# Relative-score stores cut to what is read, zeroing done once, and tail work moved into the next head

## The diff under test

Four things. Columns of `prevh` left of `max(0, 1408 - 128 i)`, which no load reads, are neither computed nor stored. The zero region of `bmath` is written once per matrix before the first head instead of once per head. The passes left at the end of a head (and, with them, those at the end of a group) are no longer drained there; they run ahead of strips 4 and 8 of the next head's first loop. The transposes of v come after the first loop and the issue of the first three skewed loads instead of ahead of the loop.

```diff
+            for p in range(2):
+                for i8 in range(8):
+                    EM("sync", "dma_start",
+                       out=AP(bmat_h[p].tensor, i8 * 128 * WS + 512,
+                              [[WS, 128], [1, 1024]]),
+                       in_=zero_bf[:],
...
+            BZA = [s_bz[0].n, s_bz[1].n]
...
-                    (transposes of v and their copies to vaug_sb; now after issue_rel(2))
...
                     for i in range(NT):
                         psl = i % 2
+                        cstart = max(0, 1408 - i * 128)
+                        if pending_trav and i in (4, 8):
+                            pending_trav.pop(0)()
                         for u in range(2):
+                            if u == 0 and cstart >= 1024:
+                                continue
...
+                                cs2 = max(cstart, 512)
                                 EM("vector", "tensor_copy",
-                                   prev_sb[:, psl * 1536 + 512: psl * 1536 + 1024],
-                                   pool_banks[bk][:],
+                                   prev_sb[:, psl * 1536 + cs2: psl * 1536 + 1024],
+                                   pool_banks[bk][:, cs2 - 512: 512],
...
-                        EM("scalar", "add", prev_sb[:, psl * 1536: psl * 1536 + 512],
-                           zero_bf[:, 0:512], plast_sb[:, i:i + 1],
-                           waits=[(s_dve, dvv)], incs=[(s_act, 1)])
+                        if cstart < 512:
+                            EM("scalar", "add",
+                               prev_sb[:, psl * 1536 + cstart: psl * 1536 + 512],
+                               zero_bf[:, 0:512 - cstart], plast_sb[:, i:i + 1],
+                               waits=[(s_dve, dvv)], incs=[(s_act, 1)])
                         EM("sync", "dma_start",
-                           out=AP(PRV.tensor, i * 128 * WS, [[WS, 128], [1, 1536]]),
-                           in_=prev_sb[:, psl * 1536:(psl + 1) * 1536],
+                           out=AP(PRV.tensor, i * 128 * WS + cstart,
+                                  [[WS, 128], [1, 1536 - cstart]]),
+                           in_=prev_sb[:, psl * 1536 + cstart:(psl + 1) * 1536],
...
-                    for i in range(8):
-                        EM("sync", "dma_start",
-                           out=AP(BM.tensor, i * 128 * WS + 512, [[WS, 128], [1, 1024]]),
-                           in_=zero_bf[:],
-                           waits=([(s_pe, bm_free[hpar]), (s_dve, MS_D)] if i == 0 else []),
-                           incs=[(s_bz[hpar], 16)])
...
-                    while pending_trav:
-                        pending_trav.pop(0)()
...
+            while pending_trav:
+                pending_trav.pop(0)()
             while pending_fin:
                 pending_fin.pop(0)[1]()
```

More of the change, by code:

```diff
@@ L247, in build @@
             PG_D = s_pg.n
+            for p in range(2):
[4 more added lines that the diff above has]
+                       in_=zero_bf[:],
+                       waits=([(s_dve, MS_D)] if (p == 0 and i8 == 0) else []),
+                       incs=[(s_bz[p], 16)])
+            BZA = [s_bz[0].n, s_bz[1].n]
             pool_banks = ps_s
@@ L371, in vT @@
                         return qkv_sb[pa:pb, 4 * T + qbase + a: 4 * T + qbase + b]
[L373 to L389, removed]
                     prv_w_val = [0, 0]
@@ L400, in build @@
                                start=True, stop=True,
-                               waits=[(s_act, bg[0]), (s_const, CONST_D),
-                                      (s_dve, bg[1])],
+                               waits=[(s_act, bg[0]), (s_act, QKV_ACT),
+                                      (s_const, CONST_D), (s_dve, bg[1])],
                                incs=[(s_pe, 1)])
@@ L408, in build @@
                                 plast_dve[0] = s_dve.n
-                                pool_state[bk][1] = s_dve.n
-                            if u == 0:
+                                cs2 = max(cstart, 512)
                                 EM("vector", "tensor_copy",
-                                   prev_sb[:, psl * 1536 + 512: psl * 1536 + 1024],
-                                   pool_banks[bk][:],
+                                   prev_sb[:, psl * 1536 + cs2: psl * 1536 + 1024],
+                                   pool_banks[bk][:, cs2 - 512: 512],
                                    waits=[(s_pe, pv), (s_prv[hpar * 2 + psl], prv_w_val[psl])],
@@ L438, in build @@
                     PREV_D1 = s_prv[hpar * 2 + 1].n
-                    for i in range(8):
-                        EM("sync", "dma_start",
-                           out=AP(BM.tensor, i * 128 * WS + 512, [[WS, 128], [1, 1024]]),
-                           in_=zero_bf[:],
-                           waits=([(s_pe, bm_free[hpar]), (s_dve, MS_D)] if i == 0 else []),
-                           incs=[(s_bz[hpar], 16)])
-                    BZ_D = s_bz[hpar].n
                     strip_exp_act = [0] * NT
@@ L467, in build @@
                     issue_rel(2)
+                    for q4 in range(4):
+                        for j in range(4):
+                            st = q4 * 4 + j
+                            EM("tensor", "transpose", ps_t[:, q4 * 256 + j * 64: q4 * 256 + (j + 1) * 64],
+                               vT(poff, poff + 64, st * 128, (st + 1) * 128),
+                               eye64_sb[poff:poff + 64, :],
+                               waits=([(s_act, max(QKV_ACT, ps_t_guard[0])),
+                                       (s_dve, ps_t_guard_d[0])] if j == 0 else []),
+                               incs=([(s_pe, 1)] if j == 3 else []))
+                        pv = s_pe.n
+                        EM("scalar", "copy",
+                           AP(vh, (hpar * 16 + q4 * 4) * 66, [[2 * 16 * 66, 128], [66, 4], [1, 64]]),
+                           ps_t[:, q4 * 256:(q4 + 1) * 256],
+                           waits=[(s_pe, max(pv, vaug_guard[hpar])), (s_dve, MS_D2)],
+                           incs=[(s_act, 1)])
+                        ps_t_guard[0] = s_act.n
+                    VAUG_ACT = s_act.n
                     for i in range(NT):
@@ L534, in build @@
                            in_=att_sb[:, att_base + s_lo: att_base + t0 + 128],
-                           waits=[(s_act, expv), (s_bz[hpar], BZ_D)],
+                           waits=[(s_act, expv), (s_bz[hpar], BZA[hpar]),
+                                  (s_pe, bm_free[hpar])],
                            incs=[(s_bw[hpar * 4 + ssl], 16)])
@@ L602, in trav_closure @@
                             att_tr_done[ssl] = s_pe.n
+                            vaug_guard[hpar] = s_pe.n
                         pending_trav.append(trav_closure)
@@ L623, in build @@
                                    transpose=True,
-                                   waits=bww + [(s_pe, bt_guard[rt])],
+                                   waits=bww + [(s_pe, bt_guard[rt]),
+                                                (s_bz[hpar], BZA[hpar])],
                                    incs=[(s_bt[rt], 16)])
@@ L679, in build @@
                             pending_fin.append((gstrip + 4, fin_closure))
-                    while pending_trav:
-                        pending_trav.pop(0)()
-                    vaug_guard[hpar] = s_pe.n
-                    bm_free[hpar] = s_pe.n
                     prev_free[hpar] = max(s_rr[hpar * 4 + q].n for q in range(4))
+            while pending_trav:
+                pending_trav.pop(0)()
             while pending_fin:
```

## The computation

```python
def attn(x, w_attn, w_proj, embk, embv):       # x: [8, 2048, 1024], here after layernorm
    qkv = x @ w_attn
    q, k, v = split into 16 heads of 64
    rel = jnp.tril(idx[:, None] - idx[None, :])
    rk = embk[rel]                             # embk has 1024 rows, the index is clamped
    rv = embv[rel]
    att = einsum('bhtd,bhsd->bhts', q, k) / 8 + einsum('bhtd,tsd->bhts', q, rk)
    att = softmax(where(causal, att, -inf))
    y = einsum('bhts,bhsd->bhtd', att, v) + einsum('bhts,tsd->bhtd', att, rv)
    return y @ w_proj

x = x + attn(layernorm(x), ...)
x = x + ffn(layernorm(x), ...)                 # router, 8 experts 1024 -> 2048 -> 1024, top one
```

## The kernel as it stood

| | before |
|---|---|
| median of 3 runs | 5501.06 us |
| lowest and highest run | 5210.35, 5506.47 us |
| the profiled execution's own time | 5203.31 us |
| its span | 5201.8 us |
| busy PE / DVE / ACT | 68% / 27% / 27% |
| PE busy, granted clock, 1500 to 2000 us | 290.26 of 500 us, 0.59 |
| PE busy, granted clock, 3000 to 5200 us | 1825.38 of 2200 us, 0.92 |
| DMA busy share, 1500 to 2000 us | 0.47 |

### Profiler output for the unedited kernel

How to read it: one execution, slowest core, us unless ns; L and a number is a source line. 1 busy time by engine, 2 the same in 40 slices (tenths; PEclk the granted TensorE clock), 3 DMA queues, 4 the chain that set the end, 5 groups by cost and what they waited for, 6 DMA issues and landing times.

```text
span 5201.8 us, 49590 instructions; the slowest of 8 cores (5166.7 to 5201.8 us)
## 1 busy us (share of the span) xinstructions
PE 3516.5 (68%) x15943; PEld 1570.3 (30%) x16129; DVE 1385.6 (27%) x2494; ACT 1381.2 (27%) x2338; POOL 213.5 (4%) x373
## 2 busy tenths in 40 slices
PE   0555557555575566566655621899999999999992
PEld 0222223222231222222222311344444444444440
DVE  1144343444442444424443321010110110011011
ACT  4423333333323332333233123112112112212210
POOL 1000000000001000000000000000000000000002
PEclk9855557555566555575555765899999999999995
DMA  4355543554445444524455321321303023030303
GB/s 100 85 125 138 141 136 85 152 140 136 143 93 136 139 133 125 153 92 129 131 150 140 115 90 37 60 44 21 65 1 65 15 51 55 11 65 1 65 1 125
DMA packets 471545, 479.92 MB, mean 92 GB/s; under 512 B 304208, under 2 KB 341088, under 8 KB 471288
## 3 DMA queue, kind: packets, MB, share of 16 engines
q1 hardware_dynamic: 389120, 322.03, 21.1%
q0 software_dynamic: 45312, 76.06, 8.9%
q10 hardware_dynamic: 36864, 78.66, 6.0%
HBM read 264.16 MB, written 221.25 MB: 93 GB/s over the span
## 4 chain that ended last, share of the span: by engine, by line
PE 54%; DMA 16%; DVE 11%; issue 8%; ACT 6%; SPq 4%; POOL 1%; DVEq 0%; ACTq 0%; POOLq 0%
PE ps_h L61 17%; PE ps_v L61 17%; PE ps_s L61 10%; PE ps_y L61 7%; DMA prevh<-prev_sb 7%; DVE fin_sb L61 4%; SPq L61 4%; DMA bt_sb<-bmath 3%; PE ps_t L61 3%; DVE ps_s L61 2%; ACT prev_sb L61 2%; DVE attT_sb L61 2%; DMA xt_sb<-x 1%; DMA rel_sb<-prevh 1%; ACT xn_sb L61 1%
## 5 line engine op out<-in xcount | busy, mean ns | idle before, releaser
L61 PE MATMUL ps_v<-w_sb,h_sb 128*128 128x512 bf16 x4014 | 884.7, 379 | 38.4 <-ACT h_sb L61 34.2
L61 PE MATMUL ps_h<-xn2T,w_sb 128*128 128x512 bf16 x4014 | 886.5, 380 | 33.1 <-DMA w_sb<-w 28.8
L61 ACT ACTIVATE h_sb<-ps_h,b1c_sb 128x512 bf16<-128x512 f32 x512 | 351.8, 687 | 1457.7 <-PE ps_h L61 1457.7
L61 DVE SCALAR_TENSOR_TENSOR acc_sb<-ps_v,g_sb,acc_sb 128x512 bf16<-128x512 f32 x256 | 192.3, 751 | 1647.2 <-PE ps_v L61 1647.2
L61 PEld LDWEIGHTS ps_v<-w_sb,h_sb 128*128 128x128 bf16 x4096 | 398.5, 98 | 524.6 <-issue 48.8
L61 PEld LDWEIGHTS ps_h<-xn2T,w_sb 128*128 128x128 bf16 x4096 | 401.1, 98 | 513.3 <-issue 31.4
L61 ACT ACTIVATE att_sb<-ps_s,cst_sb 128x512 bf16<-128x512 f32 x640 | 398.0, 685 | 578.8 <-DVE ps_s L61 447.3
L61 PE MATMUL ps_y<-attT_sb,vaug_sb 128*66 128x128 bf16 x2176 | 311.6, 292 | 271.9 <-DVE attT_sb L61 264.5
L61 DVE TENSOR_TENSOR ps_s<-ps_s,rel_sb 128x512 f32<-128x512 f32 (+3 forms) x624 | 389.5, 670 | 331.9 <-PE ps_s L61 193.2
L61 PE MATMUL ps_s<-embkRT_sb,qkv_sb 64*128 64x512 bf16 x512 | 242.9, 595 | 271.8 <-DVE plast_sb L61 270.6
L61 PE MATMUL ps_t<-eye_sb,att_sb 128*128 128x128 bf16 x2176 | 301.5, 298 | 139.0 <-ACT att_sb L61 139.0
(11 more groups left out here) (83 smaller groups left out, 1536.7 us busy)
## 6 DMA issues: line engine op xcount, KB each, us to landing
prevh<-prev_sb SPq DMA_DIRECT2D x256, 384.0 KB, 2.5
bmath<-zero_bf SPq DMA_DIRECT2D x128, 256.0 KB, 4.2
w_sb<-w POOLq DMA_DIRECT2D x64, 512.0 KB, 13.6
w_sb<-w POOLq DMA_DIRECT2D x128, 256.0 KB, 10.6
rel_sb<-prevh ACTq DMA_DIRECT2D x80, 384.0 KB, 3.8
bmath<-att_sb SPq DMA_DIRECT2D x80, 384.0 KB, 3.0
xt_sb<-x SPq DMA_DIRECT2D x32, 512.0 KB, 4.0
rel_sb<-prevh ACTq DMA_DIRECT2D x64, 256.0 KB, 3.5
```

Of the source, the lines that this page charges most:

```text
L61: ins = getattr(h, method)(*args, **kw)
```

## Measured

Change in run time: -1.8%.

Over 26 runs of each the changed kernel took 0.9819 of the time of the kernel before, 95% interval 0.9785 to 0.9853: some 94 us less, between the forecast 5170 us and its lower bound of 5100 us. The lowest runs are 5103.55 and 5201.64 us, 98 us apart. The medians, 5193.55 and 5263.89 us, hold executions in which some cores ran at a lower granted clock, which the ratio leaves out, and since the profiled execution of the changed kernel is one of them on die 0 (core 3: 5203.6 us at clock 0.720), its rows are read on core 7 (5095.8 us at 0.737).

A forecast was written before the change was run, and what follows sets the result against it. Attention was taken as bound by latency, through waits on SyncE's queue. Gains of 26 us in heads and 21 at group boundaries, less 15 at the start, took 32 us off 5203: 5171 us, forecast as 5170, range 5100 to 5235.

The forecast's parts named there:

- That attention is bound by waits and not by a busy engine: Attention stage: bound by latency, not by an engine; between two heads the chain of waits runs through SyncE's queue.
- The fill for eight strips ... 3.6 us; shorter fills and stores ... perhaps 1 us: First loop of each head: dropping eight strips' fills saves 3.6 us, shorter fills and stores in the rest perhaps 1 us.
- The pass put ahead of strip 8 ... about 2.5 us: First loop of the next head: the moved transposes-and-values pass holds strip 8's matmul, costing about 2.5 us.
- The zero stores, "I count 0.5 us": Zero stores of each head: they hold SyncE's queue 5.8 us, but the strips' stores behind need little; removal saves 0.5 us.
- The 3.77 us that the forecast took as the load's own time: After a head's relative stores: the first relative scores land in 3.77 us, the window to which the value transposes move.
- stick out by about 1 us: Transposes of v, moved under the landing of the first relative scores: they outlast it by about 1 us a head.
- At the three group boundaries ... I keep 7: Group boundaries: projections no longer wait 8 us for the passes; 7 us kept at each of three, 21 us.
- Inside a group they hid behind the transposing loads, so moving them gains nothing: Last two transposes-and-values passes of a head, inside a group: already hidden behind the transposing loads, so moving them gains nothing.
- Added ... I count 15 us, once: Kernel start: 16 zero stores, of twice the size, ahead of the first input load cost 15 us, once.
- the sum for one head: Each head: 5.1 us saved minus 3.5 us lost gives 1.6 us net, 26 us in 16 heads.
- The rival of a slower kernel: Both moved pieces fully block the store chain, 4 and 3 us a head: near 5260 us; slower by over 2%, 0.04.

## Afterwards

### Why the prediction was right in direction and too small in size

The main cause of the measured gain is the cut of what the first loop of a head computes and stores. That loop is a chain of stores into HBM with two buffer slots: each slot opens only when its store has landed. With the cut alone the kernel took 0.9752 (0.9634 to 0.987) of its time, 93 us less by the lowest runs, where the whole change gave 98 us; the 16 stores of a head fell from 33.4 to 27.6 us. The other three parts come to little together. Alone, by the lowest runs, hoisting the zeroing gives 32 us (ratio 0.9866, 0.9746 to 0.9985), moving the passes costs 20 and moving the transposes of v gives 11; the intervals of the last two include no change.

What was forecast was 32 us (16 heads of 1.6 us, 21 us at the group boundaries, 15 us lost at the start). What was measured is about 94 us, and 89 us at the end of attention. That is about three times the gain that was forecast; the time of some 5109 us still lies in the stated 5100 to 5235 us, but only 9 us above its lower end, and it is the width of the range that covers it, not the sum. By step:

- That attention is bound by waits and not by a busy engine: right. Most of what the change saved lies in waits between queue, transfers and engines; the experts are untouched, and take 2286.8 us after attention's end on core 7, at clock 0.737, where the cores of before took 2276.2 (core 7) to 2286.3 us.
- "The fill for eight strips ... 3.6 us; shorter fills and stores ... perhaps 1 us": 4.6 us forecast, 5.8 us measured with the cut alone, and split otherwise. With the computation cut and the stores left whole the 16 stores took 30.9 us, so fills, copies and matmuls were worth 2.5 us; the shorter stores were worth 3.3 us. The forecast saw that short stores are quicker but gave them, with the shorter fills, only 1 us a head. In the trace of the changed kernel a store of 128 columns lands 1.54 us after its issue, one of 256 in 1.62, of 512 in 1.94 and of 1536 in 2.4 us (medians over the heads of a core, then over the cores). The Trainium skill, "DMA: Bandwidth & Descriptors", section "Latency and other measured facts", puts most of a transfer's fixed time down to the round trip to the target memory, HBM being the slowest target. The trace agrees that most of the time is fixed, as a store of a twelfth of the bytes still needs 1.54 us of 2.4; where that time goes no run here shows.
- "The pass put ahead of strip 8 ... about 2.5 us": right, in size and place. With the passes drained at the head's end again the 16 stores took 27.7 us, against 30.1 us, and the store of strip 8 left 3.3 us sooner; the pass ahead of strip 4 delays no store.
- The zero stores, "I count 0.5 us": wrong, 2.4 us a head with the zeroing hoisted alone. The forecast looked only at the queue in which they are issued and at the stores behind them. What they held up was on another queue: a head's first three skewed loads of relative scores, which run beside them, landed in 3.96, 4.66 and 4.93 us with them and in 2.32, 2.44 and 2.49 us without (medians). The 3.77 us that the forecast took as the load's own time held this cost already.
- The transposes of v "stick out by about 1 us": too small for the same reason. Alone the move is hidden by the slow load (10.2 us from the relative stores to the first store of scores, where it was 10.0). Beside the hoisted zeroing it is not: 6.45 us become 8.6 us in the whole change, 2.1 us a head, and its chain of waits runs through the copies of v there. So the two parts share one window, and the later of them sets its end; no run makes these two alone together. Both terms were too small and they nearly cancel, which is luck.
- "At the three group boundaries ... I keep 7": 9.0 us measured, 27 us in all, but from other sources. The passes moved alone give 4.8 us of it, the transposes of v moved alone 2.8 us, the cut alone 1.1 us; the last two, which shorten the way from the projections to a group's first store from 6.0 to 2.2 us, the forecast had left out. The passes give less than 7 us in part because the projections then start at a granted clock of 0.50 for some two us, where it was 1.00, and take 42.2 to 43.2 us instead of 41.4 to 41.6 (with the passes drained at the head's end again both are back at 1.00 and 41.4 to 41.6); on two cores of the profiled execution the mean granted clock was then 0.81, the projections took 50.6 to 51.5 us, and the boundary gained almost nothing.
- "Inside a group they hid behind the transposing loads, so moving them gains nothing": nearly right. Each of the 12 gaps inside a group falls from 0.99 to 0.37 us, 7 us in all. Each of the cut, the moved passes and the moved transposes of v brings it there alone, so that their gains here do not add up; with only the zeroing hoisted it stays at 0.93 us.
- "Added ... I count 15 us, once": 14.7 us is what the 16 zero stores hold the queue for, and the first input load goes out that much later; hoisted alone they delay the first relative store by 14.0 us. In the whole change the delay is 9.1 us, since part of it is given back before a group's first store.

So the step that failed is the sum for one head, 1.6 us forecast and 4.4 us measured: 1.25 us of the difference in the relative stores, 0.9 us from there to the first transposing load, 0.5 us in the gap, the rest in the second loop. No term is off by more than some 3 us a head, but nearly all are off to the same side, and 16 heads multiply them. The rival of a slower kernel, the moved pieces standing in full in the way, comes near for the passes taken alone: moved without the rest they cost 3.4 us a head in the stores and 41 us at attention's end in the trace, though only 20 us by the lowest runs, with a ratio whose interval includes no change (1.002, 0.9958 to 1.0082). In the whole change the cut makes room for the first of them: the store of strip 4 leaves 4.8 us after a head's first one with the pass and without.

Left open: the exact shares. The parts taken one by one add up to 93 + 32 - 20 + 11 = 116 us by the lowest runs, more than the 98 us of the whole, as they would if the relief of the load and the moved transposes share a window; intervals of about one per cent, and different chips, allow no finer account.

### What to carry to other kernels

A loop that stores through few slots runs at the pace of landing plus refill: cut columns that nobody reads, since both terms fall. A transfer's duration in a trace includes what runs beside it, so a store that is on no critical path can still be paid for in a load on another queue; look at what overlaps it before calling it free. And work moved into a "waiting" loop costs whatever it puts in front of that loop's next in-order instruction: place it where no slot is being waited for.

### What the runs showed of the hardware

Stores of 128 partitions into HBM landed, from issue, in 1.54 us with 128 columns of bf16, 1.62 with 256, 1.94 with 512 and 2.4 us with 1536 (medians, in the changed kernel). A head's first three skewed loads took 2.32, 2.44 and 2.49 us with only the stores of their own chain behind them, and 3.96, 4.66 and 4.93 us with 2 MB of plain stores in flight from another queue (medians; 5.69 us in one head). TensorE began a group's projections at a granted clock of 1.00 where the transposes-and-values passes ran straight ahead of them, and at 0.50, the lower of its two levels, for about two us where these had been moved away; on two cores the mean granted clock was then 0.81 for the rest of them.
